# Fixed pages of 64 rows, one block load per expert step, ln/exp normalisation and paired row turns in a routed vision layer

**Trace summary.** One profiled execution on the slowest core, in us unless ns is written; L12 is line 12 of the kernel. 1 busy time (PEld: TensorE's weight loads), 2 busy tenths in 40 slices (PEclk: granted clock), 3 DMA queues, 4 the chain that ended last, 5 costly groups with the idle time before them and its releaser, 6 DMA issues.

```text
span 492.8 us, 12274 instructions
## 1 busy us (share of the span) xinstructions
PE 330.2 (67%) x4129; PEld 232.7 (47%) x4129; DVE 307.8 (62%) x926; ACT 208.9 (42%) x758; POOL 263.6 (53%) x306
## 2 busy tenths in 40 slices
PE   3999789999985052260237739997979889898000
PEld 2666367777763031030014427775756667676000
DVE  0344456666654987869751128887878787786261
ACT  1344355555544152150013316665656566665000
POOL 5075774444400047477777606766566666675441
PEclk9999999999995555555555559999999999998655
DMA  8800019776600001011334352333333232321491
GB/s 321 315 5 4 3 27 371 214 214 204 188 1 0 0 24 54 32 49 49 88 96 102 89 205 62 85 88 77 80 86 77 73 83 77 81 67 30 146 306 42
DMA packets 41481, 50.72 MB, mean 103 GB/s; under 512 B 10797, under 2 KB 31186, under 8 KB 41424
## 3 DMA queue, kind: packets, MB, share of 16 engines
q1 hardware_dynamic: 35600, 40.19, 27.8%
q0 software_dynamic: 5824, 9.80, 6.2%
HBM read 36.67 MB, written 15.36 MB: 106 GB/s over the span
## 4 chain that ended last, share of the span: by engine, by line
SPq 38%; PE 30%; DVE 12%; issue 7%; DMA 4%; ACT 4%; POOL 3%; POOLq 0%; DVEq 0%; ACTq 0%
SPq L425 26%; SPq L332 7%; PE bank L720 5%; SPq L322 4%; DMA arena<-y_dram 3%; PE bank L768 3%; PE bank L820 3%; PE bank L776 3%; PE bank L790 3%; PE bank L804 3%; PE bank L798 2%; PE bank L782 1%; DVE arena L1018 1%; ACT arena L657 1%; DVE arena L1025 1%
## 5 line engine op out<-in xcount | busy, mean ns | idle before, releaser
L567 POOL DMA_INDIRECT y_dram<-arena x106 | 106.9, 1009 | 71.9 <-ACT arena L700 42.1
L690 ACT ACTIVATE arena<-bank,arena 128x64 f32<-128x64 f32 x318 | 76.8, 312 | 69.2 <-PE bank L878 67.2
L1143 DVE COPY arena<-w 128x514 f32 x212 | 88.5, 459 | 27.0 <-PE bank L890 16.2
L878 PE MATMUL bank<-arena 128*64 128x64 f32 x1696 | 74.2, 231 | 1.2 <-DVE arena L1147 1.1
L558 POOL DMA_INDIRECT x_dram<-arena x48 | 47.0, 980 | 42.7 <-DVE arena L1080 28.4
L878 PEld LDWEIGHTS bank<-arena 128*64 128x64 f32 x1696 | 59.4, 140 | 14.9 <-DVE arena L1147 2.1
L890 PE MATMUL bank<-arena 128*64 128x128 f32 x848 | 65.9, 277 | 0.3 <-ACT arena L690 0.3
L521 POOL TENSOR_TENSOR arena<-arena,wp 128x592 f32<-128x592 f32 x32 | 38.1, 1192 | 35.6 <-PE bank L782 35.5
L871 PE MATMUL bank<-ident,arena 128*128 128x128 f32 x106 | 35.4, 335 | 27.6 <-DMA arena<-x_dram 27.4
L890 PEld LDWEIGHTS bank<-arena 128*64 128x64 f32 x848 | 45.8, 140 | 0.6 <-ACT arena L690 0.6
L700 ACT ACTIVATE arena<-bank,arena 128x128 f32<-128x128 f32 x106 | 40.0, 377 | 1.3 <-PE bank L890 1.0
(11 more groups left out here) (172 smaller groups left out, 591.2 us busy)
## 6 DMA issues: line engine op xcount, KB each, us to landing
w<-w_in SPq DMA_DIRECT2D x32, 514.0 KB, 4.3
w<-patches_in SPq DMA_DIRECT2D x8, 864.0 KB, 5.3
arena<-x_dram SPq DMA_DIRECT2D x212, 32.5 KB
arena<-y_dram SPq DMA_DIRECT2D x18, 256.0 KB, 3.8
x_dram<-fill SPq DMA_DIRECT2D x65, 32.5 KB, 4.3
y_dram<-arena POOLq DMA_INDIRECT x106
out<-arena SPq DMA_DIRECT2D x18, 64.0 KB, 3.3
x_dram<-arena POOLq DMA_INDIRECT x48
```

What stands on the lines that cost most here:

```text
L567: g.indirect_dma_start(y_dram, bass.IndirectOffsetOnAxis(xg[:, slot, D:D + 1].bitcast(I32), 0), y_sb[:, slot], None, bounds_check=PICKED - ...
L690: last = s.activation(hidT[:, k % 2, half, x * HALF:(x + 1) * HALF], bank[2 + k % 2][:, col:col + HALF], ACT.Relu, bias=w_now[:, k % 3, x, ...
L878: last = t.matmul(out_[c * HALF:(c + 1) * HALF, col:col + HALF], w_now[:, k % 3, x, half * P + c * HALF:half * P + (c + 1) * HALF], xgT[:, ...
L1143: v.tensor_copy(w_now[:, j % 3, x], w[:, ds(e[x] * W_COLS, W_COLS)])
```

**Starting point.**

| | us |
|---|---|
| median of three runs | 491.89 (487.72 to 492.35) |
| the profiled execution's own time | 494.57 |
| its span in the profile | 492.8 |
| PE busy | 330.2 (67%) |
| PEld busy | 232.7 (47%) |
| DVE busy | 307.8 (62%) |
| POOL busy | 263.6 (53%) |
| ACT busy | 208.9 (42%) |

**Computes.**

```python
h = _L0_tok_ref(x, w, b, 16)                     # patches @ w.T + b
h = concatenate([cls_tok, h], axis=1)            # 37 tokens for each image
h = h + attention(_layernorm(h), Wq, Wk, Wv, Wb, mixing, Wd, bd)
h = h + ffn(_layernorm(h), g1, g2, W1, b1, W2, b2)
# _layernorm: (x - m) / sqrt(v + eps)
# ffn, for each token t:
#   c1 = softmax over the top 2 of t @ g1;  c2[g] = softmax over the top 2 of t @ g2[g]
#   out = sum over g, e of c1[g] * c2[g, e] * (relu(t @ W1[g, e] + b1[g, e]) @ W2[g, e] + b2[g, e])
```

**Patch.** x_dram becomes 212 pages of 64 rows. VectorE opens pages batch by batch: after each batch it rounds every expert's count up to whole pages (by adding and subtracting 2^29), gives the newly needed pages the next numbers, and derives each row's place from its rank and the two shifts. The expert of a page is the number of (batch, expert) page ends at or below it, modulo 64. So step j always reads rows 128j to 128j+127, in one load at a static address. The whole table is filled ahead, by four DMAs of 53 pages each that are issued at attention pairs 19, 23, 27 and 31, and GpSimd waits for them ahead of its first scatter. Both LayerNorms take 1/sqrt(v + eps) as exp(-0.5 ln(v + eps)) on ScalarE, in place of a square root there and a reciprocal on VectorE; one table set is loaded at the start. Last, TensorE turns the rows of steps j and j+1 one behind the other, and then runs the layers of two steps; the turned rows get three buffers in place of two.

```diff
 LATE = 8
-CAP = TILES * P
-FILL = EXPERTS * CAP
+FILLS = 4
+ROUND = float(1 << 29)
 PICKED = T * PICKS
 NOWHERE = 1 << 30
 ROW = D + 2
 GOT = 6
 AT_ONCE = 8
-ROW_BYTES = ROW * 4
...
-        x_dram = nc.dram_tensor("x_dram", [FILL + HALF, ROW], F32, kind="Internal").ap()
+        x_dram = nc.dram_tensor("x_dram", [SLOTS, ROW], F32, kind="Internal").ap()
...
-        def fill_rows(eng):
-            for e in range(EXPERTS):
-                if e % AT_ONCE == 0:
-                    first = numbers(eng, fill_base, e, AT_ONCE, (FILL - HALF) * ROW_BYTES)
-                eng.dma_start(rows_at(first[e % AT_ONCE]), fill[:, :].bitcast(U8)).then_inc(S["filled"], 16)
...
+            pages = x_dram.rearrange("(j p) c -> p j c", p=HALF)
+            def fill_pages(k):
+                n = HALVES // FILLS
+                sp.dma_start(pages[:, k * n:(k + 1) * n], fill[:, :].unsqueeze(1).to_broadcast([HALF, n, ROW])
+                             ).then_inc(S["filled"], 16)
             for p in range(PAIRS):
                 sp.wait_ge(S["score_mm"], p + 1)
                 if p % QUAD == QUAD - 1 and p // QUAD + 2 < GROUPS_OF_IMAGES:
                     load_bias(p // QUAD + 2)
+                if p % QUAD == QUAD - 1 and p > PAIRS // 2:
+                    fill_pages(p // QUAD - FILLS)
                 if p < late:
                     load_w(p)
-            sp.wait_ge(S["counts_known"], 1)
-            fill_rows(sp)
...
-            sp.wait_ge(S["tiles_known"], 1)
-            sp.wait_ge(S["spare_filled"], 16)
-            sp.wait_ge(S["filled"], 16 * EXPERTS)
             for b in (len(batches) - 2, len(batches) - 1):
                 sp.wait_ge(dispatched[b % 2], 16 * sent(b))
+            sp.wait_ge(S["tiles_known"], 1)
             for j in range(EXPERT_TILES):
                 slot = j % RING
                 if j >= RING:
                     sp.wait_ge(y_scattered[slot], j // RING * 16)
-                if j % (AT_ONCE // 2) == 0:
-                    n = min(AT_ONCE, (EXPERT_TILES - j) * 2)
-                    first = numbers(sp, tile_base, j * 2, n, FILL * ROW_BYTES)
-                for x in range(2):
-                    row = first[j % (AT_ONCE // 2) * 2 + x]
-                    sp.dma_start(xg[x * HALF:(x + 1) * HALF, slot].bitcast(U8), rows_at(row)).then_inc(x_got[slot], 16)
+                sp.dma_start(xg[:, slot], x_dram[j * P:(j + 1) * P]).then_inc(x_got[slot], 16)
...
-            g.iota(tile_no[:, :], pattern=[[P, 2]], base=0, channel_multiplier=1, allow_small_or_imprecise_dtypes=True)
-            g.iota(expert_no[:, :], pattern=[[1, EXPERTS]], base=0, channel_multiplier=0,
-                   allow_small_or_imprecise_dtypes=True)
+            g.iota(tile_no[:, :], pattern=[[P * HALF, 2]], base=0, channel_multiplier=HALF, allow_small_or_imprecise_dtypes=True)
+            g.memset(less[:, :], -1.0 / P)
...
-            g.memset(carry[:, 1], 0.0).then_inc(S["tables_made"], 1)
+            g.memset(carry[:, 1], 0.0)
+            g.memset(limit[:, 1], 0.0)
+            g.memset(opened[:, 1], 0.0).then_inc(S["tables_made"], 1)
+            pool.wait_ge(S["filled"], 16 * FILLS)
...
+            s.preload_act_table_set("natural_log_exp_and_others")
...
-                    s.activation(spread[:, 1 - r], bank[3][:, 0:GT], ACT.Sqrt, bias=eps[:, :]).then_inc(S["spread_done"], 1)
+                    s.activation(spread[:, 1 - r], bank[3][:, 0:GT], ACT.Ln, bias=eps[:, :]).then_inc(S["logged"], 1)
+                    act.wait_ge(S["logged"], i)
+                    s.activation(inv[:, 1 - r], spread[:, 1 - r], ACT.Exp, scale=-0.5).then_inc(S["inv_done"], 1)
...
-                        s.activation(sd2[:, (i - 1) % 2:(i - 1) % 2 + 1], moments[:, (i - 1) % 2, 1:2], ACT.Sqrt,
-                                     bias=eps[:, :]).then_inc(S["sd_done"], 1)
+                        q = slice((i - 1) % 2, (i - 1) % 2 + 1)
+                        s.activation(sd2[:, q], moments[:, (i - 1) % 2, 1:2], ACT.Ln, bias=eps[:, :]).then_inc(S["logged"], 1)
+                        act.wait_ge(S["logged"], GROUPS_OF_IMAGES + i)
+                        s.activation(rstd2[:, q], sd2[:, q], ACT.Exp, scale=-0.5).then_inc(S["rstd_done"], 1)
...
+                t.matmul(bank[7][:, 0:EXPERTS], ones_b[:, :], carry[:, b % 2], start=True, stop=True).then_inc(S["totals_mm"], 1)
                 rank = bank[6][:, 0:n * EXPERTS]
                 t.matmul(rank, ones_b[:, :], seen_sum[:, :, 0:n].rearrange("p e i -> p i e"), start=True, stop=False)
                 t.matmul(rank, not_earlier[:, :], seen[:, :, 0:n].rearrange("p e i -> p i e"), start=False, stop=False)
                 t.matmul(rank, ones_b[:, :], carry[:, (b - 1) % 2].unsqueeze(1).to_broadcast([P, n, EXPERTS]),
+                         start=False, stop=False)
+                t.matmul(rank, less[:, :], limit[:, (b - 1) % 2].unsqueeze(1).to_broadcast([P, n, EXPERTS]),
                          start=False, stop=True).then_inc(S["rank_mm"], 1)
-            t.matmul(bank[5][:, 0:EXPERTS], ones_b[:, :], carry[:, (len(batches) - 1) % 2], start=True, stop=True
-                     ).then_inc(S["totals_mm"], 1)
             pe.wait_ge(S["columns_ready"], 1)
-            for c in range(4):
-                last = t.matmul(bank[7][0:1, c * P:(c + 1) * P], tile_col[:, c:c + 1], ident[:, :], start=True, stop=True)
+            for c in range(2):
+                last = t.matmul(bank[7][0:1, c * P:(c + 1) * P], page_col[:, c:c + 1], ident[:, :], start=True, stop=True)
...
-            def expert(j):
-                n = EXPERT_TILES
-                if j < n:
-                    pe.wait_ge(x_got[j % RING], 32 * (j // RING + 1))
-                    t.transpose(bank[j % 2][:, 0:P], xg[:, j % RING, 0:D], ident[:, :]).then_inc(S["x_turned"], 1)
-                if 0 <= j - 1 < n:
-                    k = j - 1
-                    pe.wait_ge(S["x_ready"], k + 1)
-                    for x, half in ((0, 0), (0, 1), (1, 0), (1, 1)):
-                        out_, col = (bank[6 + k % 2], 0) if x and half else (bank[2 + k % 2], (half * 2 + x) * HALF)
-                        for c in range(2):
-                            last = t.matmul(out_[c * HALF:(c + 1) * HALF, col:col + HALF],
-                                            w_now[:, k % 3, x, half * P + c * HALF:half * P + (c + 1) * HALF],
-                                            xgT[:, k % 2, x * HALF:(x + 1) * HALF], start=True, stop=True)
-                    last.then_inc(S["hidden_mm"], 1)
-                if 0 <= j - 2 < n:
-                    k = j - 2
-                    pe.wait_ge(S["relu_done"], k + 1)
-                    pe.wait_ge(S["last_relu"], k + 1)
-                    if k >= 2:
-                        pe.wait_ge(S["y_done"], k - 1)
-                    for half in range(2):
-                        for x in range(2):
-                            last = t.matmul(bank[4 + k % 2][x * HALF:(x + 1) * HALF, 0:D],
-                                            hidT[:, k % 2, half, x * HALF:(x + 1) * HALF],
-                                            w_now[:, k % 3, x, W1_COLS + half * D:W1_COLS + (half + 1) * D],
-                                            start=(half == 0), stop=(half == 1))
-                    last.then_inc(S["y_mm"], 1)
-            for j in range(EXPERT_TILES + 2):
-                expert(j)
+            def turn(j):
+                if j >= 2:
+                    pe.wait_ge(S["x_ready"], j - 1)
+                pe.wait_ge(x_got[j % RING], 16 * (j // RING + 1))
+                t.transpose(bank[j % 2][:, 0:P], xg[:, j % RING, 0:D], ident[:, :]).then_inc(S["x_turned"], 1)
+            def first_layer(k):
+                pe.wait_ge(S["x_ready"], k + 1)
+                for x, half in ((0, 0), (0, 1), (1, 0), (1, 1)):
+                    out_, col = (bank[6 + k % 2], 0) if x and half else (bank[2 + k % 2], (half * 2 + x) * HALF)
+                    for c in range(2):
+                        last = t.matmul(out_[c * HALF:(c + 1) * HALF, col:col + HALF],
+                                        w_now[:, k % 3, x, half * P + c * HALF:half * P + (c + 1) * HALF],
+                                        xgT[:, k % 3, x * HALF:(x + 1) * HALF], start=True, stop=True)
+                last.then_inc(S["hidden_mm"], 1)
+            def second_layer(k):
+                pe.wait_ge(S["relu_done"], k + 1)
+                pe.wait_ge(S["last_relu"], k + 1)
+                if k >= 2:
+                    pe.wait_ge(S["y_done"], k - 1)
+                for half in range(2):
+                    for x in range(2):
+                        last = t.matmul(bank[4 + k % 2][x * HALF:(x + 1) * HALF, 0:D],
+                                        hidT[:, k % 2, half, x * HALF:(x + 1) * HALF],
+                                        w_now[:, k % 3, x, W1_COLS + half * D:W1_COLS + (half + 1) * D],
+                                        start=(half == 0), stop=(half == 1))
+                last.then_inc(S["y_mm"], 1)
```

(129 more changed lines are left out.)

**Estimate beforehand.** The prediction took SyncE's issuing of two loads a step to bound the 106 expert steps, and summed 492 - 23 (steps) + 3 (page arithmetic) - 3 (embedding) + 2 (bias load) = 471 us, range 459 to 484.

**After the run.** Faster: a run takes 3.6% less time than it did.

| | before | after |
|---|---|---|
| median | 491.51 us (487.72 to 492.35, 4 runs) | 474.0 us (470.85 to 474.6, 4 runs) |
| ratio | 1 | 0.9637, 95% interval 0.9577 to 0.9697 |
| span of the profiled execution | 492.8 us | 472.9 us |
| first load of the expert steps is issued | 284.5 us | 288.6 us |
| from there to the issue of the last scatter | 174.5 us | 151.5 us |

The span is 19.9 us shorter: 23.0 us less in the expert steps, 4.1 us more ahead of them, 1.0 us less behind them. The profiled execution before took 494.57 us and lies 3.1 us above its median, the one after took 474.6 us; so the stages differ by some 2 us more than the medians do (17.5 us). The first load is issued 4.1 us later after the change, yet TensorE's first turn begins at the same time: before, that turn came 6.0 us after the issue of its load, after the change 2.0 us.

The account below looks back on a forecast made before the run.

Parts of the forecast that it names:

- the gain in the steps: Expert steps, 174 us from first load to last scatter: forecast 106 x 1.35 + 8 = 151 us, 23 us less.
- The low clock near the end of the steps: End of the expert steps: the low clock, which follows waits for loads, should go too; counted within the 151 us.
- what in a load costs: SyncE in the expert steps: two loads take 1.54 us a step; one static load takes its queue off the path.
- what bounds the steps now: Expert steps after the change: TensorE, VectorE and GpSimd, whose scatter takes about 1.0 us, meet near 1.32 to 1.38 us.
- the early fill: Ahead of the first load: removes 45 us of SyncE's work, but that ran beside GpSimd's dispatch, so no gain was counted.
- The dispatch itself: Last two batches: 56 scatters at 1.35 us behind batch 1's slots, at about 207 us, ending near 283 us anyway.
- the danger that the forecast named: Strongest way to slower: fills land only at 205 us, first load moves to some 306 us, attention stalls, time 499 us.
- the page arithmetic: VectorE's routing: about 2.5 us more in each of two batches, less one saved table load; 3 us later.
- 3 us from the reciprocals in the embedding: Embedding: reciprocals of 2.0 us on the path only in first and last group; 3 us saved with the table load.
- 2 us lost to the last bias load behind a fill: Fills beside the weight loads: they take 52 us of all engines, the last bias load queues behind one; 2 us lost.

**Why the prediction of 471 us was near, and which of its terms missed.**

The kernel went from 491.51 to 474.0 us; 471 us was forecast, with a range of 459 to 484 us.

**The main cause** is SyncE's queue in the 106 expert steps. Before, each step needed two loads of 64 rows at addresses read from a table. With those two put back into the changed kernel, and all else as changed, it took 1.0097 times the kernel before (498.3 us against 493.7 us); with two static loads 0.9847; with the one static load of 128 rows 0.9637. In the 492 us of the kernel before that is 12.3 us for doing without the dynamic addresses and 10.3 us for one load in place of two, 22.6 us together. All the rest of the change, with the two dynamic loads still in place, cost 4.8 us (1.0097), and the median gained 17.5 us. Paired turns alone, put into the kernel before, gave 1.0017, and without them the changed kernel kept all of its gain (0.956).

**Right in the mechanism, partly lucky in the number: the gain in the steps.** The forecast had the steps, from the first load to the last scatter, fall from 174 to 151 us, at 1.35 us a step and 8 us for a slow start. Measured were 174.5 and 151.5 us (the forecast took the end of the last scatter but one, 458.7 us, for the issue of the last, 459.0 us), with 1.38 us a step in the middle. But 4.1 us of the 23.0 us are not the pace of the steps: the first load reached TensorE that much sooner after its issue. From TensorE's first turn to the last scatter it was 168.5 us before and 149.5 us after, so 19.0 us less. And profiles scatter: the kernel before with paired turns, no faster in the timed runs, had 3.8 us less in this stage, and the changed kernel without its paired turns 3.3 us less than with them.

The low clock near the end of the steps went too, as forecast. TensorE had been busy for 8.2 of 10 us in 420 to 430 us and 9.0 in 430 to 440 us before the granted clock fell from 1.00, 2.4 GHz, to the level of 1.2 GHz: 446 to 449 us shows 0.52. But it does not belong to the end of the steps. In the kernel before with paired turns, 320 to 400 us shows 0.98 and the end 1.00; in the changed kernel with two dynamic loads, 320 to 400 us shows 0.96 and 420 to 430 us 0.83; in the changed kernel and in that with two static loads every window from 310 to 440 us shows 1.00. The waits and the low clock thus went together in these kernels; that the waits bring it is likely but not shown. The windows near the end of the steps, first of before, then of after (us; busy us of PE, PEld, DVE, ACT and POOL, instructions in brackets; then the granted clock, the DMA share and GB/s):

```profile
440.00:450.00 10.00, 8.40 (x128) 6.49 (x126) 6.36 (x21) 5.50 (x23) 5.90 (x6) 0.83 0.24 53
```

```profile
430.00:440.00 10.00, 6.72 (x132) 5.20 (x131) 5.30 (x18) 5.64 (x23) 7.63 (x8) 1.00 0.03 5
```

**Coarser than needed: what in a load costs.** The forecast took "a static load" off the path without saying whether the address or the count matters. Both do: two static loads still come every 0.64 us each when the queue is never idle, and such a load then takes the queue 0.60 us. At a dynamic address the spacing is the same 0.64 us, and a read of the address table of 0.53 us for every eight loads comes on top. With two static loads SyncE's queue is still the second of the chain that ended last; the page of that kernel:

```profile
PE 32%; SPq 27%; DVE 14%; POOL 10%; issue 7%; DMA 5%; ACT 3%; POOLq 0%; ACTq 0%; DVEq 0%
```

The Trainium skill, page "DMA: Bandwidth & Descriptors", section "Issuing engines are not separate DMA queues", says that the time in which a sequencer starts a DMA is usually small beside the DMA itself. Here it was not small: a load of 64 rows held the queue for 0.64 us, and the first load of the changed kernel, of 128 rows, landed 1.85 us after its issue began. As the loads of many steps overlap while their issues do not, the issue set the pace.

**Right: what bounds the steps now.** The forecast let TensorE, VectorE and GpSimd meet at 1.32 to 1.38 us, and 1.38 us was measured. TensorE comes first: in 310 to 420 us it was busy for 108.0 of 110 us (with ends of matmuls that the profile models), and its matmuls hold 63% of the chain of waits between 300 and 440 us, GpSimd's scatters 15%, VectorE's weight copies 5%; from about 403 us on the chain runs over the scatters. The weight copies add about 0.1 us a step, as TensorE's next turn waits for a copy that stands behind them on VectorE: with VectorE copying half as many words that wait went from 8.4 to 1.5 us in all, the step from 1.38 to 1.28 us, and the kernel to 466.8 us (one run) against 493.7 us before. TensorE, then busy throughout, and GpSimd's scatter (0.99 us and 0.30 us between two) bound it together.

**Missed: the early fill was worth about 4 us.** The forecast gave it nothing, as SyncE's 45 us of filling lay beside GpSimd's dispatch. They began beside it and ended behind it. Rows of the chain of waits before, the last fill and the weight loads (start us, us, what):

```profile
281.08 0.55 SPq L332
...
281.68 0.58 SPq L391
...
283.24 0.43 SPq L391
```

The dispatch itself ran much as forecast, at 1.29 us a scatter from 209.3 us in place of 1.35 us from 207 us, and its last scatter was issued at 280.3 us. But SyncE was still at its fills, then at the last four weight loads, and issued the first load of the steps 4.2 us after that scatter. That load then found the DMA engines full: 284 to 288 us shows a share of 1.01 and 406 GB/s, and the weight loads landed from 285.8 to 289.9 us. After the change these weight loads were issued at 252.3 us; the first load of the steps came 2.2 us after the last scatter and the first turn 2.0 us after the load, where it had been 6.0 us. From the last scatter of the dispatch to the first turn it was 10.2 us before and 4.1 us after. With two dynamic loads put back into the changed kernel it was 6.0 us, so some 4.2 us go to the fills and weight loads that were out of the way, and 1.8 us to the load itself. This is read from the traces, as no run has the early fill alone. The fills landed at 163.0 us, 17 us ahead of the first scatter at 180.4 us, so the danger that the forecast named, fills that land at 205 us, did not come.

**Too small: the page arithmetic.** Forecast were 2.5 us for each of two routing batches, less one saved table load, which the forecast put at 3 us in all; with the 1.28 us of a table load it is 3.7 us. From VectorE's last counting operation of batch 0 to the first scatter it took 6.6 us before and 9.6 us after; from the scan of batch 1 to that batch's first scatter 8.9 and 12.0 us. That is 3.0 and 3.1 us. Some 1.7 us of it in batch 0 are eight operations on 64 columns, and 1.6 us the three wide ones that follow; 0.5 us of address arithmetic went. VectorE's timeline after:

```profile
174.06 0.48 DVE L1068 SCALAR_TENSOR_TENSOR arena<-bank,arena 128x320 f32<-128x320 f32 x1
174.58 0.49 DVE L1070 TENSOR_TENSOR arena<-arena,bank 128x320 f32<-128x320 f32 x1
175.10 0.49 DVE L1071 TENSOR_TENSOR arena<-arena 128x320 f32<-128x320 f32 x1
```

The first scatter came 2.2 us later than before, as the ln/exp form took 0.9 us off there, that of batch 1 5.3 us later and the last one 6.1 us later. The shorter way from the last scatter to the first load brought that load back to 4.1 us later.

**Wrong: 3 us from the reciprocals in the embedding.** The step that failed read a reciprocal of 2.0 us on the chain of waits as 2.0 us to be had. The queries' product behind the last one began at 58.66 us before and at 58.23 us after: 0.43 us. Attention ended at 148.7 us in both, to 0.1 us. With square root and reciprocal put back into the changed kernel it ended 1.0 us later, where profiles of the same code differ by as much, and the first load was issued 2.0 us later; the timed runs could not tell the two kernels apart (0.9664 and 0.9637). Of the table loads the one behind attention shows on the chain: the Trainium skill, page "ScalarE: Activation LUTs", section "What ACT_TABLE_LOAD costs", has about 1283 ns for one, and the trace before agrees with 1.28 us; that section also counts some 1380 ns of draining for a switch, but in the trace before, the load at 150.68 us began 0.01 us after the work ahead of it and the next activation 0.02 us after its end, so no such time was paid there.

**Wrong: 2 us lost to the last bias load behind a fill.** The fills did queue: the DMA engines were full from 120 to 150 us and SyncE's queue was held for 11.6 us at one load of weights. But no compute engine is listed as waiting for a DMA between 100 and 150 us, so no bias came late. The step that failed took a longer queue for a late arrival without setting it against the time at which the data was needed. Something was lost all the same: from VectorE's residual addition of the first pair of images to the end of that of the last it was 79.0 us before and in the kernel before with paired turns, and 79.5 to 80.3 us in the six kernels with the early fill. Part of it is the last pair, 2.2 us before and 2.5 to 2.9 us after; the granted clock fell sooner there (140 to 150 us shows 0.96 before and 0.86 after). What made it fall sooner is open.

So the total looks better than its parts. Forecast were -23, +3, -3 and +2 us. The traces show -19.0 us from the first turn to the last scatter, -6.1 us from the last scatter of the dispatch to the first turn, +6.1 us ahead of that, and -1.0 us behind the steps: the steps gained less than forecast, the arithmetic cost more, and the early fill, which stood in no term, made up for both in part.

**Open:** whether the paired turns cost anything. The changed kernel without them was 0.8% lower, within the intervals, while two kernels with the same code for the steps differed by 2.9 us there (151.5 and 148.6 us).

**What to carry to other kernels.**

Count what the issuing queue needs for one step: issues do not overlap, even where the transfers do, and the kernels in which TensorE waited longest for loads also had some 3 us or more of lower granted clock in the steps. Merging two loads into one and making the address static are two gains, to be priced apart; here they were worth 10 and 12 us. And look at what the queue does last before a stage begins: fills and weight loads that ended behind the dispatch held up the first load of the steps. An instruction on the chain of waits is worth at most the distance to the next thing that was about to bind, so look for that before its whole duration goes into a sum.

**What had not been expected of the hardware.**

A static load of 64 rows (32.5 KB) and one at an address from a register came at the same spacing, 0.64 us, when SyncE's queue never paused. A single static load of 128 rows (65 KB), issued with pauses, is recorded with only 0.32 us. Two answers for 310 to 420 us, the changed kernel first, then the one with two static loads (duration ns: min/median/max):

```profile
L410 SPq DMA_DIRECT2D arena<-x_dram x80: 319/320/1461, 311.8 to 419.8; - x80
```

```profile
L411 SPq DMA_DIRECT2D arena<-x_dram x155: 444/597/1843, 310.0 to 419.8; - x155
```

So the median under load was nearly twice that with pauses, for half the bytes. Long ones belong to the queue that never pauses: 20 of the 212 loads there took 0.9 us or more, while of the 106 loads of the changed kernel one took more than 0.45 us, the 1461 ns above. No run here tells what makes either.
